# Between the expert steps: pieces of projection, hash and first preparation cut finer and put at other half steps

## The chip, the cores and the metric

The kernel runs on one core of one Trainium2 chip. Its engines are TensorE (PE in the profile), VectorE (DVE), ScalarE (ACT), GpSimd (POOL) and SyncE (SP); each works through its own list of instructions in order and meets the others at semaphores. The metric is the device time of one execution in microseconds, given as the median of several runs.

## The reference, cut to what matters

Two layers are computed, each an attention-like block and a feed-forward block, with a layer norm after every one:

```python
x = L0_attn_x                                        # (2, 1024, 128)
x = _layernorm(x + _L0_attn_ref(x, ...))             # time mix, channel mix
x = _layernorm(x + _L0_ffn_ref(x, ...))              # 8 experts, top 2, capacity 512
x = _layernorm(x + _L1_attn_ref(x, ...))             # 16 heads of 8, hash mask
x = _layernorm(x + _L1_ffn_ref(x, ...))              # 8 dense SwiGLU experts, summed
```

What the change touches is the start of the third line, which is computed between the expert steps of the second. The layer norm's output is projected, and from the projected `qkh` (query and key are the same) come the hash bits and the scores:

```python
qk = hidden_states @ qk_w.T + qk_b; v = hidden_states @ v_w.T + v_b
norms = norm(qkh, axis=-1); max_norm = max(norms, axis=2)         # over the tokens
xk = qkh * (0.75 / max_norm); nk2 = sum(xk * xk)
P = [xk, 0.5 - nk2, 0.5 - nk2 * nk2]; Q = [qkh / norms, 0, 0]
mask = where((Q @ hash_a >= 0)[:, None] == (P @ hash_a >= 0)[None, :], 0, -10000)
probs = softmax(qkh @ qkh.T / sqrt(8) + mask); ctx = probs @ vh
```

## The kernel before, in words

The 2048 tokens are 16 tiles of 128, in 4 chunks of 512; chunks 0 and 1 are the first batch, 2 and 3 the second. The mixture of experts of layer 0 runs in 32 steps q = 8c + e, chunk by chunk and in each chunk expert by expert (`experts`). A step has hidden matmuls (L808: 12 of 128x512, three f16 products for each of four tiles), two ScalarE activations for each tile (L846, L847), a low part on VectorE (L864: h minus its f16 half, four of 128x512), out matmuls (L821: 48 of 128x128) and a gated sum on VectorE (L873: four of 128x128 into `moe`). They are software pipelined by one step. The lists are written out by hand, and in each there are two places a step for other work, the half steps (q, 0) and (q, 1):

```python
# tensor:  hidden_tensor(q + 1); beside(q, 0); out_tensor(q);  beside(q, 1)
# vector:  low_vector(q + 1);    beside(q, 0); out_vector(q);  beside(q, 1)
# scalar:  hidden_scalar(q + 1); beside(q, 0);                 beside(q, 1)
```

Hidden matmuls use four PSUM banks and wait until ScalarE has read a tile (`hh_ready`); out matmuls use banks 4 and 5 in turn and wait for all four low parts of their step (`hl_ready`); ScalarE writes `h32` into a ring of four tiles and waits until the low part of the step before has read the tile. Banks 6 and 7 belong to the pieces in the half steps.

The pieces are those of `project` (pj) and `sides` (pr), for the first batch. When chunk c's eight steps are done, VectorE takes its statistics and norm (`stats`, `norm` L1159), TensorE turns the normed tokens (`turn_x` L1266), ScalarE copies them out (`take_x` L1141), TensorE projects them in two pairs (`qkv` L1275), VectorE adds the bias and writes q and v (`take_qkv` L1176), GpSimd multiplies by the hash vector (`hash_terms` L1130) and VectorE reduces (`reduce_terms` L1185 to L1188). With both chunks there, the largest norm is found: over tokens (`longest_tokens` L1191), turned on TensorE (`turn_longest` L1280), over the rest (`longest_heads` L1197), a root on GpSimd, three diagonal matrices (`scales` L1206), spread over the partitions by a matmul (`spread_scales` L1284) and copied (`take_scales` L1211). Then the bits (`bits_first` L1223 to L1227, `bits_last` L1232 to L1238), counted by a matmul (`counts` L1290) that gives the correction for heads with all bits alike (`lift` L1244). Then `prepare` and `write_sides` lay out both sides of the first group's score matmuls (L1369, L1317 to L1329), which TensorE turns in two halves, each through banks 6 and 7 (`turn_sides` L1383); VectorE copies each half out (`take_q` L1375, `take_k` L1379). A second half is turned only when `kT_ready` says that the first has left the banks. The second batch goes through the same functions in layer 1 (`attend`), between attention steps. Layer 1 begins after all engines have ended layer 0.

Of the kernel before, what the change touches and what calls it, by code (L numbers as in the profile page):

```python
# [21 lines left out]
E = 8  # L22
# [5 lines left out]
DH = C // HEADS  # L28
# [866 lines left out]
def layer0_rest(nc, g, a, pj, pr):  # L895

    with ExitStack() as ctx:
# [30 lines left out]
        @block.scalar  # L928
        def _(act):
            cm.scalar(act)  # L930
            ro.scalar(act)

            def beside(act, q, part):
                ro.beside_scalar(act, q, part)
                for c in range(CPB):
                    if (q, part) == ((c + 1) * E + 2, 0):
                        pj.take_x(act, c, pb[:, 6, :])

            pb = g.pb
            ex.scalar(act, beside)  # L940

        @block.vector
        def _(dve):
            pb = g.pb
            cm.vector(dve)
            ro.vector(dve)

            def beside(dve, q, part):
                ro.beside_vector(dve, q, part)
                if part == 0:  # L950
                    return
                if q == 5:
                    pj.take_weights(dve, pb[:, 6, :], pb[:, 7, :])
                for c in range(CPB + 1):
                    q0 = (c + 1) * E
                    if q == q0 - 1:
                        dve.wait_ge(ex.out_used, q + 1)
                        pj.stats(dve, c)
                    if q == q0:
                        pj.norm(dve, c)  # L960
                    if c == CPB:
                        continue
                    if q == q0 + 3:
                        pj.take_qkv(dve, c, 0, pb[:, 7, :])
                    if q == q0 + 4:
                        pj.take_qkv(dve, c, 1, pb[:, 6, :])
                    if q == q0 + 5:
                        pj.reduce_terms(dve, c)
                if q == 2 * E + 5:
                    pj.longest_tokens(dve, 0)  # L970
                if q == 2 * E + 6:
                    pj.longest_heads(dve, 0, pb[:, 7, :])
                if q == 3 * E:
                    pj.scales(dve, 0)
                if q == 3 * E + 1:
                    pj.take_scales(dve, 0, pb[:, 7, :])
                    pj.bits_first(dve, 0)
                if q == 3 * E + 2:
                    pj.bits_last(dve, 0)
                if q == 3 * E + 3:  # L980
                    pj.lift(dve, 0, pb[:, 7, :])
                if q == 3 * E + 4:
                    pr.prepare(dve, 0)
                if q == 3 * E + 5:
                    pr.take_q(dve, 0, 0, pb[:, 6, :])
                    pr.take_k(dve, 0, 0, pb[:, 7, :])
                if q == 3 * E + 6:
                    pr.take_q(dve, 0, 1, pb[:, 6, :])
                    pr.take_k(dve, 0, 1, pb[:, 7, :])

            ex.vector(dve, beside)

        @block.tensor
        def _(pe):
# [4 lines left out]
            def beside(pe, q, part):  # L999
# [5 lines left out]
                for c in range(CPB):  # L1005
                    q0 = (c + 1) * E
                    if (q, part) == (q0 + 1, 1):
                        pj.turn_x(pe, c, pb[:, 6, :])
                    if (q, part) == (q0 + 3, 0):
                        pj.qkv(pe, c, 0, pb[:, 7, :])  # L1010
                    if (q, part) == (q0 + 3, 1):
                        pj.qkv(pe, c, 1, pb[:, 6, :])
                if (q, part) == (2 * E + 6, 0):
                    pj.turn_longest(pe, 0, pb[:, 7, :])
                if (q, part) == (3 * E + 1, 0):
                    pj.spread_scales(pe, 0, pb[:, 7, :])
                if (q, part) == (3 * E + 3, 0):
                    pj.counts(pe, 0, pb[:, 7, :])
                if (q, part) == (3 * E + 5, 0):
                    pe.wait_ge(pj.n1_ready, 1)  # L1020
                    pr.turn_sides(pe, 0, 0, pb[:, 6, :], pb[:, 7, :])
                if (q, part) == (3 * E + 6, 0):
                    pe.wait_ge(pr.kT_ready, 1)
                    pr.turn_sides(pe, 0, 1, pb[:, 6, :], pb[:, 7, :])
# [4 lines left out]
def project(nc, g, a, ctx):  # L1029
# [198 lines left out]

    def bits_last(dve, b):
        go = link(dve)  # L1230
        for i, part in enumerate((nsq2, tmp)):
            go(nc.vector.tensor_scalar(flat(part), flat(part), -1.0, 0.5, ALU.mult, ALU.add))  # L1232
            go(nc.vector.tensor_scalar(flat(part), flat(part), bcast[:, 2 * C + DH + i:2 * C + DH + i + 1], None, ALU.mult))
        go(nc.vector.tensor_tensor(flat(tmp), flat(tmp), flat(nsq2), ALU.add))
        go(nc.vector.tensor_tensor(flat(pk), flat(pk), flat(tmp), ALU.add))
# [57 lines left out]
    stage.take_x, stage.stats, stage.norm, stage.take_weights, stage.take_qkv = take_x, stats, norm, take_weights, take_qkv  # L1293
    stage.reduce_terms, stage.longest_tokens, stage.longest_heads = reduce_terms, longest_tokens, longest_heads
    stage.scales, stage.take_scales, stage.bits_first, stage.bits_last, stage.lift = scales, take_scales, bits_first, bits_last, lift
    stage.turn_weights, stage.turn_x, stage.qkv, stage.turn_longest = turn_weights, turn_x, qkv, turn_longest
# [15 lines left out]

def write_sides(nc, g, G, qs, ks, scaled, go, ready, with_lift, scale=DH ** -0.5):

# [5 lines left out]
    if with_lift:  # L1320
        nc.vector.tensor_copy(side_rows(qs, 2, 1).bitcast(F32R), one_group(g.lift, G))
    go(nc.vector.tensor_copy(side_rows(ks, 4, DH).bitcast(F32R), one_group(g.q, G)))
    nc.vector.tensor_copy(side_rows(ks, 4 + DH, DH), side_rows(ks, 4, DH))
    nc.vector.tensor_tensor(side_rows(ks, 4 + 2 * DH, DH), one_group(g.q, G), side_rows(ks, 4, DH), ALU.subtract)
# [3 lines left out]
    nc.vector.tensor_tensor(side_rows(qs, 4 + DH, DH), flat, side_rows(qs, 4, DH), ALU.subtract)  # L1328
    nc.vector.tensor_copy(side_rows(qs, 4 + 2 * DH, DH), side_rows(qs, 4, DH)).then_inc(ready, 1)  # L1329


def sides(nc, g, ctx):
# [29 lines left out]

    def prepare(dve, G):

        if G == 0:
            dve.wait_ge(cleared, 7)
        else:
            dve.wait_ge(k_turned, 2 * G)
        nc.vector.tensor_copy(va[:, G % 2, :, :, 0:DH].rearrange("p t h d -> p (t h) d"), one_group(g.v, G))  # L1369
        write_sides(nc, g, G, qs, ks, scaled, chain(dve, prep_step, steps), prep_ready, True,  # L1370
                    g.calm[:, 0:1] if G < HG else DH ** -0.5)

# [22 lines left out]
    def turn_sides(pe, G, half, q_ps, k_ps):  # L1395
        turn_q(pe, G, half, q_ps)
        turn_k(pe, G, half, k_ps)

    stage.clear, stage.prepare, stage.take_q, stage.take_k = clear, prepare, take_q, take_k
    stage.turn_q, stage.turn_k, stage.turn_sides = turn_q, turn_k, turn_sides  # L1400
# [174 lines left out]
def attend(nc, g, a, m, ctx, pj, pr, rescued, following):  # L1575
# [87 lines left out]
    def vector(dve):  # L1663
# [42 lines left out]
        def second_half(G):  # L1706
# [12 lines left out]
            if G == 2:  # L1719
                pj.bits_first(dve, 1)  # L1720
                pj.bits_last(dve, 1)

# [602 lines left out]
```

## Time and profile before

| what | value |
|---|---|
| median of 3 runs | 883.46 us (883.13 to 883.49) |
| the profiled execution's own time | 883.16 us |
| its span, mean granted clock of TensorE | 881.4 us, 0.94 |
| busy: PE, DVE, ACT, POOL | 752.0, 560.0, 598.9, 73.8 us |
| instructions | 15125 |

The span runs from the first to the last instruction that the profiler recorded; the execution's own time has some 1.8 us around it. Matmuls overlap, so a busy TensorE is one that always has a matmul in flight. The granted clock is the share of the full 2.4 GHz that TensorE was given. The expert steps take the stretch from about 166 to 354 us.

### The profile page before, as it was taken

How to read it: one execution, taken by the hardware profiler on the slowest of the kernel's cores; microseconds unless marked ns; L12 is line 12 of the kernel's file. 1: busy time of each engine (PE TensorE's matmuls, PEld its weight loads, DVE VectorE, ACT ScalarE, POOL GpSimd, SP SyncE). 2: the span in 40 equal slices, each digit the busy share in tenths (PEclk: the TensorE clock that was granted, in tenths of full speed). 3: DMA queues.
4: the chain of work that ended last, by engine and by line, in shares of the span. 5: the costliest groups of instructions: out<-in, count | busy, mean ns of one | idle time of the engine just before them, and what ended most of it. 6: DMA issues, size and time to landing. Idle time of an engine off the chain costs nothing.

```text
span 881.4 us, 15125 instructions
## 1 busy us (share of the span) xinstructions
PE 752.0 (85%) x5283; PEld 376.0 (43%) x5283; DVE 560.0 (64%) x1186; ACT 598.9 (68%) x929; POOL 73.8 (8%) x75
## 2 busy tenths in 40 slices
PE   3541686899999989798998699888999999999996
PEld 1211465577777666332232122222444444444442
DVE  1998697667787898534554223342766777776775
ACT  5322432578898886799998799999565555565553
POOL 2415314000010100100000000000000000000000
PEclk9665797799999999999999799999999999999999
DMA  7000000000000000211011101000000000000000
GB/s 236 16 0 27 1 1 7 0 1 2 2 1 2 2 1 1 73 36 37 1 37 36 39 1 38 1 1 1 1 0 1 1 12 1 1 13 1 1 13 13
DMA packets 18108, 14.49 MB, mean 16 GB/s; under 512 B 1094, under 2 KB 14841, under 8 KB 18041
## 3 DMA queue, kind: packets, MB, share of 16 engines
q1 hardware_dynamic: 18040, 13.60, 5.2%
q8 instruction: 42, 0.69, 0.4%
q14 instruction: 26, 0.21, 0.1%
HBM read 12.55 MB, written 1.05 MB: 15 GB/s over the span
## 4 chain that ended last, share of the span: by engine, by line
PE 32%; ACT 14%; issue 10%; DVE 3%; POOL 0%; DVEq 0%; POOLq 0%; ACTq 0%
ACT ex_scores L1643 13%; PE pb L2117 13%; PE pb L2103 7%; PE pb L1781 5%; PE pb L1755 3%; PE pb L1383 2%; DVE fd_hl L2050 1%; PE pb L1739 1%; PE pb L1275 1%; DVE fd_stats L1937 0%; DVE moe L2042 0%; ACT ex_scores L2019 0%; DVE moe L1947 0%; DVE w1l L1672 0%; DVE x L1666 0%
## 5 line engine op out<-in xcount | busy, mean ns | idle before, releaser
L1643 ACT ACTIVATE ex_scores<-pb 128x1024 f32<-128x1024 f32 x256 | 239.0, 1066 | 20.1 <-PE pb L1755 18.0
L2019 ACT ACTIVATE ex_scores<-pb 128x512 f32<-128x512 f32 x128 | 76.4, 597 | 107.0 <-PE pb L2117 107.0
L1781 PE MATMUL pb<-ex_scores,va 128*32 128x512 f32 x1024 | 137.7, 611 | 0.4 <-ACT ex_scores L1643 0.4
L2057 DVE SCALAR_TENSOR_TENSOR ex_scores<-pb,ex_scores 128x512 f32<-128x512 f32 x128 | 88.5, 691 | 74.1 <-PE pb L2117 60.8
L846 ACT ACTIVATE h<-pb,cols 128x512 f32<-128x512 f32 x128 | 89.6, 700 | 40.1 <-issue 17.4
L864 DVE TENSOR_TENSOR hl<-h,hh 128x512 f16<-128x512 f32 x128 | 87.4, 706 | 32.4 <-ACT hh L847 31.5
L2117 PE MATMUL pb<-xh,w1h 128*128 128x512 f16 x256 | 97.0, 379 | 0.0
L2117 PE MATMUL pb<-xl,w1h 128*128 128x512 f16 x256 | 97.0, 379 | 0.0
L2117 PE MATMUL pb<-xh,w1l 128*128 128x512 f16 x256 | 97.0, 379 | 0.0
L1755 PE MATMUL pb<-qT,kT 32*128 32x512 f32 x512 | 66.1, 504 | 30.3 <-ACT ex_scores L1643 22.7
L821 PE MATMUL pb<-w0h,hh 128*128 128x128 f16 x512 | 89.7, 222 | 2.2 <-DVE hl L864 2.2
L847 ACT ACTIVATE hh<-pb,cols 128x512 f16<-128x512 f32 x128 | 90.1, 704 | 0.0
L821 PE MATMUL pb<-w0h,hl 128*128 128x128 f16 x512 | 89.7, 222 | 0.0
L821 PE MATMUL pb<-w0l,hh 128*128 128x128 f16 x512 | 89.7, 222 | 0.0
L2050 DVE TENSOR_TENSOR fd_hl<-ex_scores,fd_hh 128x512 f16<-128x512 f32 x128 | 87.2, 681 | 0.1
L2013 ACT ACTIVATE fd_hh<-ex_scores 128x512 f16<-128x512 f32 x128 | 79.6, 622 | 0.9 <-DVE ex_scores L2057 0.9
L1755 PEld LDWEIGHTS pb<-qT,kT 32*128 32x128 f32 x512 | 25.3, 185 | 107.6 <-ACT ex_scores L1643 82.8
L821 PEld LDWEIGHTS pb<-w0h,hh 128*128 128x128 f16 x512 | 50.9, 99 | 5.5 <-DVE hl L864 2.7
L821 PEld LDWEIGHTS pb<-w0l,hh 128*128 128x128 f16 x512 | 50.9, 99 | 3.0
L2103 PE MATMUL pb<-fd_hh,w1h 128*128 128x512 f16 x128 | 48.6, 380 | 3.5 <-DVE fd_hl L2050 3.1
L821 PEld LDWEIGHTS pb<-w0h,hl 128*128 128x128 f16 x512 | 51.0, 100 | 0.0
L808 PE MATMUL pb<-xh,w0h 128*128 128x512 f16 x128 | 49.5, 387 | 0.0
(268 smaller groups left out, 1085.0 us busy)
## 6 DMA issues: line engine op xcount, KB each, us to landing
raw<-in_L_ffn_w_dram SPq DMA_DIRECT2D x16, 256.0 KB, 5.7
at_raw<-in_L_ffn_Wg_dram SPq DMA_DIRECT2D x8, 256.0 KB, 2.7
at_raw<-in_L_ffn_Wu_dram SPq DMA_DIRECT2D x8, 256.0 KB, 3.2
at_raw<-in_L_ffn_Wd_dram SPq DMA_DIRECT2D x8, 256.0 KB, 3.9
x<-in_L_attn_x_dram SPq DMA_DIRECT2D x4, 256.0 KB, 3.2
out_dram<-moe SPq DMA_DIRECT2D x4, 256.0 KB, 2.3
w_k<-in_L_attn_W_key_dram SPq DMA_DIRECT2D x1, 256.0 KB, 2.8
w_v<-in_L_attn_W_value_dram SPq DMA_DIRECT2D x1, 256.0 KB, 3.2
```

The lines of the kernel that those rows point to most:

```text
L821: last = nc.tensor.matmul(out_bank(q)[:, tok], lhs[:, q % 2, k, tok], rhs[:, e, w2], start=(k == 0 and j == 0), stop=(k == HC - 1 and j == 2))
L846: nc.scalar.activation(h32[:, k, :], hid_bank(k), ACT.Relu, scale=1.0 / W_SCALE, bias=b1)
L847: nc.scalar.activation(hh[:, q % 2, k, :], hid_bank(k), ACT.Relu, scale=1.0 / W_SCALE, bias=b1).then_inc(hh_ready, 1)
L864: nc.vector.tensor_tensor(hl[:, q % 2, k, :], h32[:, k, :], hh[:, q % 2, k, :], ALU.subtract).then_inc(hl_ready, 1)
L1643: nc.scalar.activation(ex[:, u % EXB, 2 * pair:2 * pair + 2, :], slot(n), ACT.Exp).then_inc(exp_done, 1)
L1755: nc.tensor.matmul(slot(u * PAIRS + pair)[:, i, :], kT[part, G % 2, kt * P:(kt + 1) * P], qT[part, G % 2, half * CH:(half + 1) * CH], star ...
L1781: last = nc.tensor.matmul(pv_bank(half)[h * AUG:(h + 1) * AUG, :], va[:, G % 2, kt, h, :], ex[:, u % EXB, h, :], start=(kt == 0), stop=(kt ...
L2013: nc.scalar.activation(hh[:, k, :], h32[:, k % 2, :], ACT.Copy).then_inc(hh_ready, 1)
L2050: nc.vector.tensor_tensor(hl[:, k, :], h32[:, k % 2, :], hh[:, k, :], ALU.subtract).then_inc(hl_ready, 1)
L2057: nc.vector.scalar_tensor_tensor(out=h32[:, k % 2, :], in0=up_ps(k), scalar=1.0 / W_SCALE, in1=silu[:, k % 2, :], op0=ALU.mult, op1=ALU.mu ...
L2103: last = nc.tensor.matmul(sum_ps(c), w[:, bass.ds(e, 1), wd], h[:, k, :], start=False, stop=False, skip_group_check=True)
L2117: last = nc.tensor.matmul(ps, lhs[:, bass.ds(e, 1), w], rhs[:, x], start=(i == 0), stop=(i == 2))
```

## The change

The pieces keep their instructions. Two functions are cut in two: of `bits_last` the first four instructions become `bits_mid`, and `prepare` (with `write_sides`) becomes `prepare_first`, up to the first rounded copy of the key side, and `prepare_last`. The places move as follows (chunk c has q0 = 8(c + 1)); what isn't in the table stays.

| piece, engine | before | after |
|---|---|---|
| `turn_x`, TensorE | (q0 + 1, 1) | (q0 + 1, 0) |
| `take_x`, ScalarE | (q0 + 2, 0) | (q0 + 1, 1) |
| `qkv` pair 0 and 1, TensorE | (q0 + 3, 0), (q0 + 3, 1) | (q0 + 2, 0), (q0 + 2, 1) |
| `take_qkv` pair 0 and 1, VectorE | (q0 + 3, 1), (q0 + 4, 1) | (q0 + 2, 1), (q0 + 3, 1) |
| `reduce_terms`, VectorE | (q0 + 5, 1) | (q0 + 4, 1) |
| `longest_tokens`, VectorE | (21, 1) | (21, 0) |
| `turn_longest`, TensorE | (22, 0) | (21, 1) |
| `scales`, VectorE | (24, 1) | (24, 0) |
| `spread_scales`, TensorE | (25, 0) | (24, 1) |
| `take_scales`, VectorE | (25, 1) | (25, 0) |
| `bits_first`, VectorE | (25, 1) | (25, 1) |
| `bits_mid`, `bits_last`, VectorE | (26, 1), both | (26, 0), (26, 1) |
| `prepare_first`, `prepare_last`, VectorE | (28, 1), both | (28, 0), (28, 1) |
| `turn_sides` halves 0 and 1, TensorE | (29, 0), (30, 0) | (29, 1), (30, 1) |
| `take_q`, `take_k` halves 0 and 1, VectorE | (29, 1), (30, 1) | (30, 0), (31, 0) |

The diff, without the lists of names that stages export:

```diff
@@ -933,7 +933,7 @@
             def beside(act, q, part):
                 ro.beside_scalar(act, q, part)
                 for c in range(CPB):
-                    if (q, part) == ((c + 1) * E + 2, 0):
+                    if (q, part) == ((c + 1) * E + 1, 1):
                         pj.take_x(act, c, pb[:, 6, :])
 
             pb = g.pb
@@ -947,44 +947,47 @@
 
             def beside(dve, q, part):
                 ro.beside_vector(dve, q, part)
-                if part == 0:
-                    return
-                if q == 5:
+                if (q, part) == (5, 1):
                     pj.take_weights(dve, pb[:, 6, :], pb[:, 7, :])
                 for c in range(CPB + 1):
                     q0 = (c + 1) * E
-                    if q == q0 - 1:
+                    if (q, part) == (q0 - 1, 1):
                         dve.wait_ge(ex.out_used, q + 1)
                         pj.stats(dve, c)
-                    if q == q0:
+                    if (q, part) == (q0, 1):
                         pj.norm(dve, c)
                     if c == CPB:
                         continue
-                    if q == q0 + 3:
+                    if (q, part) == (q0 + 2, 1):
                         pj.take_qkv(dve, c, 0, pb[:, 7, :])
-                    if q == q0 + 4:
+                    if (q, part) == (q0 + 3, 1):
                         pj.take_qkv(dve, c, 1, pb[:, 6, :])
-                    if q == q0 + 5:
+                    if (q, part) == (q0 + 4, 1):
                         pj.reduce_terms(dve, c)
-                if q == 2 * E + 5:
+                if (q, part) == (2 * E + 5, 0):
                     pj.longest_tokens(dve, 0)
-                if q == 2 * E + 6:
+                if (q, part) == (2 * E + 6, 1):
                     pj.longest_heads(dve, 0, pb[:, 7, :])
-                if q == 3 * E:
+                if (q, part) == (3 * E, 0):
                     pj.scales(dve, 0)
-                if q == 3 * E + 1:
+                if (q, part) == (3 * E + 1, 0):
                     pj.take_scales(dve, 0, pb[:, 7, :])
+                if (q, part) == (3 * E + 1, 1):
                     pj.bits_first(dve, 0)
-                if q == 3 * E + 2:
+                if (q, part) == (3 * E + 2, 0):
+                    pj.bits_mid(dve, 0)
+                if (q, part) == (3 * E + 2, 1):
                     pj.bits_last(dve, 0)
-                if q == 3 * E + 3:
+                if (q, part) == (3 * E + 3, 1):
                     pj.lift(dve, 0, pb[:, 7, :])
-                if q == 3 * E + 4:
-                    pr.prepare(dve, 0)
-                if q == 3 * E + 5:
+                if (q, part) == (3 * E + 4, 0):
+                    pr.prepare_first(dve, 0)
+                if (q, part) == (3 * E + 4, 1):
+                    pr.prepare_last(dve, 0)
+                if (q, part) == (3 * E + 6, 0):
                     pr.take_q(dve, 0, 0, pb[:, 6, :])
                     pr.take_k(dve, 0, 0, pb[:, 7, :])
-                if q == 3 * E + 6:
+                if (q, part) == (3 * E + 7, 0):
                     pr.take_q(dve, 0, 1, pb[:, 6, :])
                     pr.take_k(dve, 0, 1, pb[:, 7, :])
 
@@ -1004,22 +1007,22 @@
                     pj.turn_weights(pe, pb[:, 6, :], pb[:, 7, :])
                 for c in range(CPB):
                     q0 = (c + 1) * E
-                    if (q, part) == (q0 + 1, 1):
+                    if (q, part) == (q0 + 1, 0):
                         pj.turn_x(pe, c, pb[:, 6, :])
-                    if (q, part) == (q0 + 3, 0):
+                    if (q, part) == (q0 + 2, 0):
                         pj.qkv(pe, c, 0, pb[:, 7, :])
-                    if (q, part) == (q0 + 3, 1):
+                    if (q, part) == (q0 + 2, 1):
                         pj.qkv(pe, c, 1, pb[:, 6, :])
-                if (q, part) == (2 * E + 6, 0):
+                if (q, part) == (2 * E + 5, 1):
                     pj.turn_longest(pe, 0, pb[:, 7, :])
-                if (q, part) == (3 * E + 1, 0):
+                if (q, part) == (3 * E, 1):
                     pj.spread_scales(pe, 0, pb[:, 7, :])
                 if (q, part) == (3 * E + 3, 0):
                     pj.counts(pe, 0, pb[:, 7, :])
-                if (q, part) == (3 * E + 5, 0):
+                if (q, part) == (3 * E + 5, 1):
                     pe.wait_ge(pj.n1_ready, 1)
                     pr.turn_sides(pe, 0, 0, pb[:, 6, :], pb[:, 7, :])
-                if (q, part) == (3 * E + 6, 0):
+                if (q, part) == (3 * E + 6, 1):
                     pe.wait_ge(pr.kT_ready, 1)
                     pr.turn_sides(pe, 0, 1, pb[:, 6, :], pb[:, 7, :])
 
@@ -1226,11 +1229,14 @@
         go(nc.vector.tensor_tensor(flat(tmp), flat(nsq2), flat(nsq2), ALU.mult))
         go(nc.vector.tensor_tensor(pk, of_batch(qa, b), per_head(heads_of(scb[:, b, 0, :])), ALU.mult))
 
-    def bits_last(dve, b):
+    def bits_mid(dve, b):
         go = link(dve)
         for i, part in enumerate((nsq2, tmp)):
             go(nc.vector.tensor_scalar(flat(part), flat(part), -1.0, 0.5, ALU.mult, ALU.add))
             go(nc.vector.tensor_scalar(flat(part), flat(part), bcast[:, 2 * C + DH + i:2 * C + DH + i + 1], None, ALU.mult))
+
+    def bits_last(dve, b):
+        go = link(dve)
         go(nc.vector.tensor_tensor(flat(tmp), flat(tmp), flat(nsq2), ALU.add))
         go(nc.vector.tensor_tensor(flat(pk), flat(pk), flat(tmp), ALU.add))
         nc.vector.tensor_scalar(flat(hk), flat(pk), 0.0, None, ALU.is_ge).then_inc(hk_ready, 1)
@@ -1310,7 +1317,7 @@
     return buf[:, :, :, lo:lo + n].rearrange("p t h d -> p (t h) d")
 
 
-def write_sides(nc, g, G, qs, ks, scaled, go, ready, with_lift, scale=DH ** -0.5):
+def write_sides_first(nc, g, G, qs, ks, scaled, go, with_lift, scale=DH ** -0.5):
 
 
     flat = scaled[:, :, :, :].rearrange("p t h d -> p (t h) d")
@@ -1320,6 +1327,12 @@
     if with_lift:
         nc.vector.tensor_copy(side_rows(qs, 2, 1).bitcast(F32R), one_group(g.lift, G))
     go(nc.vector.tensor_copy(side_rows(ks, 4, DH).bitcast(F32R), one_group(g.q, G)))
+
+
+def write_sides_last(nc, g, G, qs, ks, scaled, go, ready, with_lift):
+
+
+    flat = scaled[:, :, :, :].rearrange("p t h d -> p (t h) d")
     nc.vector.tensor_copy(side_rows(ks, 4 + DH, DH), side_rows(ks, 4, DH))
     nc.vector.tensor_tensor(side_rows(ks, 4 + 2 * DH, DH), one_group(g.q, G), side_rows(ks, 4, DH), ALU.subtract)
     if with_lift:
@@ -1327,6 +1340,11 @@
     go(nc.vector.tensor_copy(side_rows(qs, 4, DH).bitcast(F32R), flat))
     nc.vector.tensor_tensor(side_rows(qs, 4 + DH, DH), flat, side_rows(qs, 4, DH), ALU.subtract)
     nc.vector.tensor_copy(side_rows(qs, 4 + 2 * DH, DH), side_rows(qs, 4, DH)).then_inc(ready, 1)
+
+
+def write_sides(nc, g, G, qs, ks, scaled, go, ready, with_lift):
+    write_sides_first(nc, g, G, qs, ks, scaled, go, with_lift)
+    write_sides_last(nc, g, G, qs, ks, scaled, go, ready, with_lift)
 
 
 def sides(nc, g, ctx):
@@ -1360,15 +1378,22 @@
         nc.gpsimd.memset(ks[:, :, :, 2:4], 1.0).then_inc(cleared, 1)
         nc.gpsimd.memset(va[:, :, :, :, DH:DH + 1], 1.0).then_inc(cleared, 1)
 
-    def prepare(dve, G):
+    def prepare_first(dve, G):
 
         if G == 0:
             dve.wait_ge(cleared, 7)
         else:
             dve.wait_ge(k_turned, 2 * G)
         nc.vector.tensor_copy(va[:, G % 2, :, :, 0:DH].rearrange("p t h d -> p (t h) d"), one_group(g.v, G))
-        write_sides(nc, g, G, qs, ks, scaled, chain(dve, prep_step, steps), prep_ready, True,
-                    g.calm[:, 0:1] if G < HG else DH ** -0.5)
+        write_sides_first(nc, g, G, qs, ks, scaled, chain(dve, prep_step, steps), True,
+                          g.calm[:, 0:1] if G < HG else DH ** -0.5)
+
+    def prepare_last(dve, G):
+        write_sides_last(nc, g, G, qs, ks, scaled, chain(dve, prep_step, steps), prep_ready, True)
+
+    def prepare(dve, G):
+        prepare_first(dve, G)
+        prepare_last(dve, G)
 
     def take_q(dve, G, half, ps):
         dve.wait_ge(q_turned, 2 * G + half + 1)
@@ -1718,6 +1744,7 @@
                 pj.longest_tokens(dve, 1)
             if G == 2:
                 pj.bits_first(dve, 1)
+                pj.bits_mid(dve, 1)
                 pj.bits_last(dve, 1)
 
         for G in range(NG):
```

## Rows read from the trace of the kernel before

**Rows 1.** windows: us, busy PE, PEld, DVE, ACT, POOL, PEclk, DMA, GB/s

```profile
174.00:354.00 180.00, 173.52 (x1927) 127.88 (x1925) 142.79 (x357) 144.14 (x245) 8.25 (x6) 1.00 0.01 2
...
166.27:171.50 5.23, 5.23 (x49) 5.04 (x49) 2.61 (x4) 3.37 (x7) 0.00 (x0) 0.50 0.01 2
...
359.82:363.20 3.38, 3.38 (x16) 1.35 (x8) 0.00 (x0) 2.38 (x4) 0.00 (x0) 0.50 0.49 165
```

**Rows 2.** timeline of TensorE: start, us, line, operation, [idle before and releaser]

```profile
298.47 0.28 PE L1280 MATMUL pb<-ident,pj_mx 128*16 128x128 f32 x1 [1.91 <-DVE pj_mx L1191]
...
315.53 0.30 PE L1284 MATMUL pb<-pj_diag,pj_ones 16*128 16x48 f32 x1 [0.97 <-DVE pj_diag L1206]
...
327.96 0.38 PE L1290 MATMUL pb<-moe,pj_ones 128*128 128x128 f32 x1 [1.37 <-DVE moe L1236]
...
341.08 0.30 PE L1383 MATMUL pb<-ident,qs 128*128 128x128 f32 x1 [2.09 <-DVE qs L1329]
...
350.79 0.22 PE L821 MATMUL pb<-w0h,hl 128*128 128x128 f16 x1
...
351.07 0.23 PE L821 MATMUL pb<-w0h,hh 128*128 128x128 f16 x1
```

**Rows 3.** timeline of TensorE, edges of hidden and out matmuls

```profile
220.79 0.22 PE L821 MATMUL pb<-w0h,hl 128*128 128x128 f16 x1
...
220.84 0.38 PE L808 MATMUL pb<-xh,w0h 128*128 128x512 f16 x1
...
223.43 0.22 PE L821 MATMUL pb<-w0h,hh 128*128 128x128 f16 x1
...
226.11 0.61 PE L1266 MATMUL pb<-ident,x 128*128 128x128 f32 x4
...
254.69 0.38 PE L808 MATMUL pb<-xh,w0h 128*128 128x512 f16 x1
...
311.80 0.38 PE L808 MATMUL pb<-xh,w0h 128*128 128x512 f16 x1
...
344.66 0.38 PE L808 MATMUL pb<-xh,w0h 128*128 128x512 f16 x1
```

**Rows 4.** timeline of VectorE, steps 8, 14, 21 and 24

```profile
221.84 1.12 DVE L873 SCALAR_TENSOR_TENSOR moe<-pb,gate_down,moe 128x128 f32<-128x128 f32 x4
...
222.88 1.11 DVE L1159 TENSOR_SCALAR x<-moe,pj_mv,pj_rs 128x128 f32<-128x128 f32 x4
...
256.06 1.12 DVE L873 SCALAR_TENSOR_TENSOR moe<-pb,gate_down,moe 128x128 f32<-128x128 f32 x4
...
298.03 0.38 DVE L1191 TENSOR_REDUCE pj_mx<-pj_nsq 128x16 f32<-128x128 f32 x1
...
312.80 1.12 DVE L873 SCALAR_TENSOR_TENSOR moe<-pb,gate_down,moe 128x128 f32<-128x128 f32 x4
...
314.98 0.50 DVE L1206 TENSOR_SCALAR pj_diag<-ident,pj_colv 16x16 f32<-16x16 f32 x3
```

**Rows 5.** timeline of VectorE, steps 25 and 26

```profile
318.77 1.13 DVE L873 SCALAR_TENSOR_TENSOR moe<-pb,gate_down,moe 128x128 f32<-128x128 f32 x4 [0.62 <-PE pb L821]
...
321.94 1.90 DVE L864 TENSOR_TENSOR hl<-h,hh 128x512 f16<-128x512 f32 x3
...
324.23 0.69 DVE L864 TENSOR_TENSOR hl<-h,hh 128x512 f16<-128x512 f32 x1 [0.39 <-ACT hh L847]
...
324.84 1.12 DVE L873 SCALAR_TENSOR_TENSOR moe<-pb,gate_down,moe 128x128 f32<-128x128 f32 x4
```

**Rows 6.** timeline of VectorE, steps 28 to 30

```profile
340.65 0.29 DVE L1329 COPY qs<-qs 128x256 f32<-128x256 f32 x1
...
345.90 0.68 DVE L1375 CAST qT<-pb 128x512 fp32r<-128x512 f32 x1
...
346.50 0.68 DVE L1379 CAST kT<-pb 128x512 fp32r<-128x512 f32 x1
...
350.32 0.69 DVE L864 TENSOR_TENSOR hl<-h,hh 128x512 f16<-128x512 f32 x1 [0.46 <-ACT hh L847]
```

More of the change, by code:

```diff
@@ L1294, in project @@
     stage.reduce_terms, stage.longest_tokens, stage.longest_heads = reduce_terms, longest_tokens, longest_heads
+    stage.bits_mid = bits_mid
     stage.scales, stage.take_scales, stage.bits_first, stage.bits_last, stage.lift = scales, take_scales, bits_first, bits_last, lift
@@ L1397, in turn_sides @@
         turn_k(pe, G, half, k_ps)
+    stage.prepare_first, stage.prepare_last = prepare_first, prepare_last
     stage.clear, stage.prepare, stage.take_q, stage.take_k = clear, prepare, take_q, take_k
```

## The prediction

> **What bounds the kernel now.** I began with the page's shares by engine and its chain of work that ended last. The chain names lines of the second layer almost alone, so it says nothing on the stage that the change touches; that stage I read from the windows view and then from TensorE's own timeline. From 174 to 354 us TensorE is busy for 173.52 of 180 us at a granted clock of 1.00, that is at 2.4 GHz, while VectorE has 142.79 and ScalarE 144.14 [rows 1]. TensorE is the bound there, and 6.48 us of idle time is all that a better placement can win. Nearly all of it is four waits, each in front of one of the small pieces: 1.91, 0.97, 1.37 and 2.09 us, all released by VectorE, and a fifth of 0.22 (350.79 to 351.07, where the matmuls around it stand 0.06 apart) before the last out matmuls [rows 2]. A wait costs 0.16 more than its idle time, since a matmul in a full queue starts 0.16 to 0.17 before the modelled end of the one ahead (220.79 + 0.22 against 220.84) [rows 3]. So the five cost 2.07, 1.13, 1.53, 2.25 and 0.22: 7.20 us.
>
> Two lengths do the rest. A step is 2.59 us of hidden matmuls (220.84 to 223.43) and 2.68 of out matmuls (to 226.11), 5.27 together [rows 3]. And VectorE stands behind: it has finished the low part of step q+1, and so reaches its first place in step q, 1.00 us after TensorE could start the hidden matmuls of step q+2 (221.84 against 220.84, and 312.80 against 311.80), 1.37 us after where a reduction stood in the step ahead (256.06 against 254.69) [rows 3, 4]. The low parts wait for ScalarE there (0.39 before 324.23), so this lag comes back in each step. Only just after a wait of TensorE is it gone: at 318.77 VectorE itself had waited 0.62 for TensorE's out matmuls, and started 0.20 after the slot (0.04 after their modelled end) [rows 5].
>
> **The change part by part.** No instruction is added or removed; only places change. So each term is a wait of TensorE after, less the one before. A signal from VectorE reaches TensorE in 0.05 to 0.06 us (298.03 + 0.38 to 298.47; 314.98 + 0.50 to 315.53) [rows 2, 4].
>
> *Turning the normed tokens*, steps 9 and 17: from behind the out matmuls to in front of them, with the norm on VectorE left where it was. The norm of step 8 ends at 222.88 + 1.11 = 223.99 [rows 4]; TensorE now asks at 223.43 instead of 226.11 [rows 3] and gets it at 224.04. That is 0.61 of wait where 2.12 us of cover stood, and twice, for the two chunks: **+1.22**. Bounds: 0 if the norm came 0.8 us earlier, as after a wait of TensorE, and 1.11 each if the whole norm had to be waited for. I take the row itself. ScalarE's copy of the turned tokens, the projection matmuls, their evictions and the reductions all move up by one half step or a whole one, together: TensorE asks for the copy only after another 2.59 us of hidden matmuls, and GpSimd's product keeps its whole step between eviction and reduction. I put these at 0, with 0 to 0.7 (one VectorE pass) as bounds.
>
> *Turning the largest norms*, from in front of out 22 to behind out 21. The reduction over tokens now stands right behind a low part and in front of the gated sum, in the step after the second chunk's reductions, which is the situation of 256.06 in the first chunk: lag 1.37, the reduction 0.38, the signal 0.06 [rows 4]. TensorE waits 1.81 instead of 2.07: **-0.26**. With the lag of 0.20 it would be 0.64.
>
> *Spreading the scales*, from in front of out 25 to behind out 24; the three diagonal writes go ahead of the gated sum and the norm. They start with the lag, at 312.80, take 0.50 (the row of 314.98) and signal in 0.05, while TensorE asks at 311.80: 1.55 instead of 1.13, **+0.42** [rows 3, 4]. Being half a step earlier costs TensorE more than VectorE gains. With the lag of 0.20 it would be 0.75.
>
> *Bits in three pieces.* Taking the scales goes ahead of gated sum 25, the middle bits ahead of gated sum 26, but the count on TensorE still stands in front of out 27. Between the low part of step 27 and the hash bit VectorE does the same instructions as before in another order (324.84 to the count at 327.96), so the split itself gives nothing [rows 2, 5]. The cost is upstream: before, TensorE's wait at out 25 had let VectorE catch up, and gated sum 25 ran at lag 0.20. Now it runs at 1.00, so scales, gated sum and first bits (318.77 to 321.94) end 0.80 later. The four low parts, 0.61 apart (324.23 to 324.84), then start at 322.74 and run back to back to 325.16, where they ended for the next at 324.84: **+0.32** [rows 5]. Bounds 0 and 0.80.
>
> *First preparation.* It is cut around gated sum 28 but ends after the same work, at 340.65 + 0.29 = 340.94 [rows 6]. TensorE had asked at 341.08 - 2.25 = 338.83; it now asks behind out 29, at 341.51, and waits for nothing: -2.25 [rows 2]. But the second half needs the banks emptied, and the two copies that empty them move from step 29 to the first place of step 30, behind the low part of step 31. That ends for the next instruction at 350.32 + 0.61 = 350.93, 6.27 after the step's first hidden matmul at 344.66 [rows 3, 6]. The copies take 1.28 (345.90 to 346.50 + 0.68), the signal 0.06, so 7.61; TensorE asks at 5.27. It waits 2.34, and the fifth wait of 0.22 goes, as the low part is long done by then. Together **-0.13**. With the lag of 0.20 the wait would be 1.54.
>
> The sum is 1.22 - 0.26 + 0.42 + 0.32 - 0.13 = +1.57 us. The profiled execution took 883.16 us; the median of the three runs is 883.46, 0.30 above it. So 884.73 on the profiled scale, **885.0** as a median, 0.18% more than before. The second layer starts behind gated sum 31 in both, and nothing in it changes order.
>
> **Rivals.**
> *VectorE keeps up* (faster). If TensorE's waits let VectorE run at lag 0.20 everywhere, as at 318.77, the waits are 0 for both token turns, 0.64, 0.75, 1.53, 0 and 1.54: 4.46 against 7.20, so -2.7 and 880.7. Against it: step 24 is at 1.00 again (312.80), two steps behind the wait of 298.47 [rows 2, 4]. It decides whether ScalarE's pace is left behind for longer than one step.
> *The waits go altogether* (faster). Each result would be there before it is asked for: -7.2, 876.3. For it speaks only that the two sides are asked for half a step later; tokens, norms and scales are asked for earlier.
> *The clock falls in the last wait* (slower). The rows hold 1.00 through idle stretches of 1.91 and 2.09 [rows 1, 2], but 0.50, 1.2 GHz, from 359.82 to 363.20, just behind the change of layers, where TensorE had been idle and then only partly busy. The new wait of 2.34 is longer than any in the stage, and 48 out matmuls follow it with little else. At 0.50 such a block took 5.23 (166.27 to 171.50) instead of 2.68 [rows 1, 3]: +2.55 on top of the forecast, 887.6. The mechanism is one place, step 30, and decides when TensorE's pause there is read as idle.
> The Trainium skill (TensorE: Matmul & The Clock Gate, Part 1: The HAM clock gate) says that idleness of TensorE takes the clock to half and that the chip's check on it runs free of the kernel's start; by that rule the fall could come in some executions only, and the rows of 359.82 agree that it exists, while none here shows it for a pause of 2.3 us.
>
> **How the numbers follow.** The forecast has 0.73, and spreads by about 0.8 us to both sides, from the lags (1.00 or 1.37) and the 0.80 of the bits. What this kernel's measurement can tell from no change is 0.2%, 1.77 us, so 881.7 to 885.2 counts as no change; the forecast lies just inside, and I give 0.45 of its 0.73 to no change and 0.28 to slower. VectorE keeping up has 0.07, no waits at all 0.04, the clock 0.10. What is left, 0.06, is half no change and half slower. Faster 0.11, no change 0.48, slower 0.41. The range leaves out no-waits, most of the keeping up and the clock's full price: 882.4 to 886.9; the forecast's own is 884.2 to 885.8.
>
> **What would show it.** Right: in the trace after, two new waits of about 0.6 on the norm ahead of the out matmuls of steps 9 and 17; about 1.8 before turning the largest norms, 1.55 before the scales, 1.85 before the counts; no wait before the first sides and about 2.3 on the copy of the keys before the second; TensorE's idle time in the stage near 7.8 us by the windows view (six waits that cost 8.77, less 0.16 each). Wrong: token turns without a wait (then the first term falls), VectorE's first places starting less than 0.5 behind TensorE's slot, a second sides wait under 1.5, or a granted clock below 1.00 between 174 and 356.

## The result

The changed kernel takes 886.72 us (median of 13 runs, 884.80 to 887.64); the one before, beside it, 883.91 (13 runs). The ratio is 1.0024, with a 95% interval of 1.0015 to 1.0033, that is 2.1 us more (1.3 to 2.9); the two medians alone are 2.8 apart. The forecast was 885.0, 1.57 us more, in a range of 882.4 to 886.9.

### The profile page after: what moved, and what is told of

The parts are those of the page before. It is cut to its first block, busy times and chain, and to the rows that moved or that the text cites. A ratio compares the mean times of both kernels' runs of the same rounds, so it can differ in the third digit from the quotient of the medians.

```text
span 884.1 us, 15126 instructions
## 1 busy us (share of the span) xinstructions
PE 751.4 (85%) x5283; PEld 377.1 (43%) x5283; DVE 559.4 (63%) x1186; ACT 599.3 (68%) x929; POOL 74.3 (8%) x75
## 4 chain that ended last, share of the span: by engine, by line
PE 32%; ACT 13%; issue 10%; DVE 3%; POOL 0%; DVEq 0%; POOLq 0%; ACTq 0%
PE pb L2144 13%; ACT ex_scores L1669 13%; PE pb L2130 7%; PE pb L1808 6%; PE pb L1782 3%; PE pb L1408 2%; DVE fd_hl L2077 1%; PE pb L1766 1%; PE pb L1281 1%; DVE fd_stats L1964 0%; ACT ex_scores L2046 0%; DVE moe L2069 0%; DVE moe L1974 0%; DVE w1l L1698 0%; DVE ex_scores L2084 0%
```

## The profile after

The profiled execution took 885.84 us. TensorE's timeline after the change shows its waits in the places forecast. The rows have start, duration, line, operation and the idle time before; lines are those of the changed file (L1272 turns the normed tokens, L1286 the largest norms, L1290 spreads the scales, L1296 counts, L1408 turns the sides):

```profile
223.28 0.30 PE L1272 MATMUL pb<-ident,x 128*128 128x128 f32 x1 [0.54 <-DVE x L1162]
...
268.40 0.30 PE L1272 MATMUL pb<-ident,x 128*128 128x128 f32 x1 [0.55 <-DVE x L1162]
...
296.23 0.28 PE L1286 MATMUL pb<-ident,pj_mx 128*16 128x128 f32 x1 [1.66 <-DVE pj_mx L1194]
...
313.70 0.30 PE L1290 MATMUL pb<-pj_diag,pj_ones 16*128 16x48 f32 x1 [1.39 <-DVE pj_diag L1209]
...
329.04 0.38 PE L1296 MATMUL pb<-moe,pj_ones 128*128 128x128 f32 x1 [1.69 <-DVE moe L1242]
...
342.59 0.28 PE L1408 MATMUL pb<-ident,qs 128*128 128x128 f32 x1
...
351.08 0.33 PE L1408 MATMUL pb<-ident,qs 128*128 128x128 f32 x1 [2.18 <-DVE kT L1404]
```

Against [rows 2]: the token turn, which had no wait, has 0.54 (0.55 in step 17); the norms have 1.66 for 1.91, the scales 1.39 for 0.97, the counts 1.69 for 1.37; the first sides start at 342.59 straight behind the out matmuls where 2.09 stood; and 2.18 stands in front of the second sides, which had none. With 0.16 each that is 0.70, 0.71, 1.82, 1.55, 1.85 and 2.34, 8.97 us for the 7.20 of before: **+1.77**.

VectorE's timeline holds the other ends of these waits (norm, reduction over tokens, diagonals, first of the four low parts of step 27, end of the preparation, the two copies):

```profile
222.03 1.10 DVE L1162 TENSOR_SCALAR x<-moe,pj_mv,pj_rs 128x128 f32<-128x128 f32 x4
...
295.80 0.37 DVE L1194 TENSOR_REDUCE pj_mx<-pj_nsq 128x16 f32<-128x128 f32 x1
...
313.16 0.49 DVE L1209 TENSOR_SCALAR pj_diag<-ident,pj_colv 16x16 f32<-16x16 f32 x3
...
323.50 2.50 DVE L864 TENSOR_TENSOR hl<-h,hh 128x512 f16<-128x512 f32 x4
...
341.73 0.29 DVE L1342 COPY qs<-qs 128x256 f32<-128x256 f32 x1
...
349.74 0.68 DVE L1400 CAST qT<-pb 128x512 fp32r<-128x512 f32 x1
...
350.34 0.68 DVE L1404 CAST kT<-pb 128x512 fp32r<-128x512 f32 x1
```

The norm ends at 223.13, the copies at 350.34 + 0.68 = 351.02. The stage is best measured from the first out matmul of step 2 to the end of the last one. Until then both kernels run the same instructions; even so that part took 182.76 us before and 181.91 after, and up to 183.58 in the profiles below, so the whole spans say less than the stage. The windows view (stretch, its length, busy PE, PEld, DVE, ACT, POOL, PEclk, DMA, GB/s) of the kernel before gives that stretch and the rest of its span:

```profile
182.76:353.93 171.17, 164.76 (x1846) 121.90 (x1844) 136.97 (x343) 137.06 (x233) 8.25 (x6) 1.00 0.01 2
...
353.93:881.40 527.47, 481.13 (x2933) 184.37 (x2933) 287.70 (x614) 389.99 (x527) 13.19 (x14) 0.98 0.05 15
```

And of the kernel after, with the last 48 out matmuls and the part of them at the lower clock:

```profile
181.91:356.48 174.57, 166.57 (x1846) 123.74 (x1844) 136.81 (x343) 137.25 (x233) 8.65 (x6) 0.99 0.01 2
...
352.01:356.48 4.47, 4.47 (x50) 4.29 (x47) 1.24 (x3) 0.00 (x0) 0.00 (x0) 0.62 0.00 0
...
352.14:355.50 3.36, 3.36 (x35) 3.36 (x33) 1.11 (x2) 0.00 (x0) 0.00 (x0) 0.50 0.00 0
...
356.48:884.10 527.62, 481.79 (x2933) 184.58 (x2933) 287.72 (x614) 390.22 (x527) 13.19 (x14) 0.98 0.05 15
...
588.00:602.00 14.00, 10.47 (x84) 3.15 (x84) 6.31 (x18) 12.46 (x15) 1.02 (x1) 1.00 0.00 0
```

174.57 against 171.17 is **+3.40**, not +1.77. The difference is in the last out matmuls: 352.01 to 356.48, 4.47 us where such a block takes 2.84 (2.68 and the tail of the last matmul). From 352.14 to 355.50 the granted clock was 0.50, 1.2 GHz; TensorE had waited from 348.90 to 351.08 ahead of it. That is the rival on the clock, to which the prediction gave 0.10. The rest of the span is alike, 527.62 and 527.47. The whole spans are 2.7 apart: 3.40 in the stage, 0.15 behind it, less the 0.85 ahead of it.

## The experiments

Theory W: the change is worth the difference of TensorE's waits, each set by how far VectorE stands behind. Rival C: the fall of the clock adds about as much again. "Stage" below is the stretch from the first out matmul of step 2 to the end of the last one, read in the one profiled execution of each kernel.

| kernel | stage, us | less before | waits: W's sum less before | median, us | ratio to before (95%) |
|---|---|---|---|---|---|
| before | 171.17 | | | 883.91 | |
| changed | 174.57 | +3.40 | +1.77 | 886.72 | 1.0024 (1.0015 to 1.0033) |
| changed, again | 174.57 | +3.40 | +1.77 | 886.55 | 1.0028 (1.0017 to 1.0040) |
| turns back | 171.46 | +0.29 | +0.35 | 883.94 | 0.9996 (0.9985 to 1.0006) |
| sides back | 173.06 | +1.89 | +1.90 | 885.87 | 1.0021 (1.0011 to 1.0032) |
| busy wait | 172.92 | +1.75 | +1.77 | 886.65 | 1.0029 (1.0017 to 1.0042) |
| own banks | 170.78 | -0.39 | -0.57 | 884.26 | 1.0003 (0.9993 to 1.0013) |
| asked later | 169.32 | -1.85 | -1.60 | 883.97 | 0.9997 (0.9984 to 1.0010) |
| only turns | 172.60 | +1.43 | +1.40 | 887.21 | 1.0032 (1.0021 to 1.0042) |
| no waits | 164.40 | -6.77 | -6.90 | 877.36 | 0.9919 (0.9901 to 0.9936) |
| cuts undone | 174.50 | +3.33 | +1.77 | 887.08 | 1.0046 (1.0030 to 1.0062) |

W's sum starts from the waits measured in the changed kernel, 1.77, and takes off or adds what the expectation of each run names. In the two columns of differences W holds within 0.25 us in all rows but three: the changed kernel, its repetition and the one without the cuts, and these three profiled executions are the ones whose clock fell in step 30. The timed runs are a coarser measure: ratio less one, times 884, differs from the stage's difference by -1.3 to +1.6 us over these rows.

**The changed kernel again.** No edit.

> The changed kernel once more, to see whether the fall of the clock behind the last wait belongs to it. Theory W (waits alone): TensorE's six waits in the expert steps come again, 0.70, 0.70, 1.82, 1.55, 1.85 and 2.34 us, 8.96 against 7.20 before, so +1.75 us whatever the clock does. Rival C (clock): the granted clock falls to 0.50 behind the wait of 2.34 in step 30, the 48 out matmuls take about 4.4 us instead of 2.84, and this comes again in each execution, for +3.4 us in all. If the fall comes in some executions only, between +1.75 and +3.4.

The six waits came again and so did the fall, in the profiled execution; for the timed ones only a mean clock is on record. The windows view, stage and the lower clock behind the last wait:

```profile
183.58:358.15 174.57, 166.57 (x1846) 123.76 (x1844) 136.82 (x343) 137.25 (x233) 8.65 (x6) 0.99 0.01 2
...
353.90:357.20 3.30, 3.30 (x35) 3.30 (x32) 1.03 (x2) 0.00 (x0) 0.00 (x0) 0.50 0.00 0
```

**Turns back.** The turn of the tokens behind the out matmuls again:

```diff
-                    if (q, part) == (q0 + 1, 0):
+                    if (q, part) == (q0 + 1, 1):
                         pj.turn_x(pe, c, pb[:, 6, :])
```

> The turn of the normed tokens goes back behind the out matmuls of steps 9 and 17; all else as changed. W: both waits of 0.70 go to 0 and no other wait changes, so 1.40 us less than the changed kernel, 0.35 above the one before (ratio about 1.0004 without a fall of the clock). C: the last wait stays at 2.34, so whatever the clock costs stays too. A rival that has the turns hidden by ScalarE or VectorE anyway: no difference to the changed kernel.

The two waits are gone and the others stand (waits view: who waited for whom, total, times, longest):

```profile
PE pb L1408 <- DVE kT L1404: 2.2, 1, 2.2
...
PE pb L1296 <- DVE moe L1242: 1.7, 1, 1.7
...
PE pb L1286 <- DVE pj_mx L1194: 1.6, 1, 1.6
...
PE pb L1290 <- DVE pj_diag L1209: 1.4, 1, 1.4
```

W is right on the stage. C's half of the expectation failed in an instructive way: the last wait is still there, 2.17, but the clock did not fall behind it. The windows view of the last out matmuls, and of a stretch in the second layer:

```profile
350.60:353.45 2.85, 2.85 (x50) 2.67 (x47) 1.25 (x3) 0.00 (x0) 0.00 (x0) 1.00 0.00 0
...
591.20:598.00 6.80, 6.37 (x32) 1.86 (x32) 2.91 (x4) 4.82 (x6) 0.00 (x0) 0.50 0.00 0
```

So the same wait was followed by a fall at one place and by none 1.40 us earlier. And the clock fell elsewhere, at the change from attention to the feed-forward block, which the changed kernel passed at 1.00 (588.00 to 602.00 above). The median is 2.6 us below that of the changed kernel's repetition, 1.40 by the waits; in the profiles the stage is 3.1 shorter and the rest 1.0 longer than in the changed kernel.

**Sides back.** Preparation, turns and copies of the sides at the places of before:

```diff
-                if (q, part) == (3 * E + 4, 0):
+                if (q, part) == (3 * E + 4, 1):
                     pr.prepare_first(dve, 0)
-                if (q, part) == (3 * E + 6, 0):      # take_q, take_k, half 0
+                if (q, part) == (3 * E + 5, 1):
-                if (q, part) == (3 * E + 7, 0):      # half 1
+                if (q, part) == (3 * E + 6, 1):
-                if (q, part) == (3 * E + 5, 1):      # turn_sides half 0
+                if (q, part) == (3 * E + 5, 0):
-                if (q, part) == (3 * E + 6, 1):      # half 1
+                if (q, part) == (3 * E + 6, 0):
```

> The preparation and both turns of the sides and their copies go back to the places of before; all else as changed. W: the last wait (2.34) goes, the first sides wait comes back at 2.25 and the wait of 0.22 before the last out matmuls too: 0.13 more than the changed kernel. C: with no wait just in front of the last 48 out matmuls the clock stays at 1.00 there, their time falls from 4.47 to 2.84 in the profile, and the kernel is up to 1.5 us faster than the changed one.

The windows view:

```profile
182.59:355.65 173.06, 165.12 (x1846) 121.99 (x1844) 136.90 (x343) 137.06 (x233) 8.64 (x6) 1.00 0.01 2
```

The stage is 173.06, 0.12 above what the waits alone make of the changed kernel (171.17 + 1.77 = 172.94; 0.13 was expected) and 1.5 below its profile: moving the sides won next to nothing by itself, as the term of -0.13 says, and put a pause ahead of the last block, where the clock then fell in three of three profiles. The median is 0.7 us below that of the changed kernel, less than the intervals can tell apart.

**Busy wait.** Ten matmuls in the last wait, into bank 0 (the line that exports `hh_ready` is left out here and below):

```diff
                 if (q, part) == (3 * E + 6, 1):
+                    pe.wait_ge(ex.hh_ready, 4 * 31 + 1)
+                    for i in range(10):
+                        nc.tensor.matmul(pb[:, 0, :], g.w0h[:, 0, 0:P], g.xh[:, 0:CH], start=True, stop=True)
                     pe.wait_ge(pr.kT_ready, 1)
```

> The changed kernel with ten matmuls of 128x512 f16 in front of the wait on the copies in step 30, into a bank that is free there and whose result nobody reads: 10 x 0.216 = 2.16 us of work in a wait of 2.34. W: the wait ends when it ended, since VectorE's copies end it, so no difference to the changed kernel in an execution without a fall. C: TensorE is not idle, the granted clock stays at 1.00, the 48 out matmuls take 2.84 instead of 4.47, and the stage is 1.6 us shorter than in the profile of the changed kernel.

The windows view: stage, last out matmuls, rest of the span, and a stretch of the second layer:

```profile
183.24:356.16 172.92, 167.09 (x1856) 123.03 (x1854) 136.81 (x343) 137.25 (x233) 8.65 (x6) 1.00 0.01 2
...
353.50:356.16 2.66, 2.66 (x48) 2.49 (x45) 1.06 (x2) 0.00 (x0) 0.00 (x0) 1.00 0.00 0
...
356.16:885.30 529.14, 484.31 (x2934) 184.66 (x2933) 287.76 (x614) 390.31 (x527) 13.21 (x14) 0.98 0.05 15
...
595.80:599.20 3.40, 3.40 (x16) 0.99 (x16) 2.39 (x2) 2.46 (x4) 0.00 (x0) 0.51 0.00 0
```

The block runs at 1.00 and the stage is 1.65 shorter, so the fall does come from TensorE's pause. But the median, 886.65, is that of the changed kernel. In this execution the rest of the span took 529.14 instead of 527.62, with a fall at 595.80 that the changed kernel's profile did not have. That this late fall is the price of the filled wait is not shown: the kernel without the cuts, below, has both the fall in step 30 and a late one. Why the median did not move stays open.

**Own banks.** The second half of the sides through banks 0 and 1:

```diff
                 if (q, part) == (3 * E + 7, 0):
-                    pr.take_q(dve, 0, 1, pb[:, 6, :])
-                    pr.take_k(dve, 0, 1, pb[:, 7, :])
+                    pr.take_q(dve, 0, 1, pb[:, 0, :])
+                    pr.take_k(dve, 0, 1, pb[:, 1, :])
...
                 if (q, part) == (3 * E + 6, 1):
-                    pe.wait_ge(pr.kT_ready, 1)
-                    pr.turn_sides(pe, 0, 1, pb[:, 6, :], pb[:, 7, :])
+                    pe.wait_ge(ex.hh_ready, 4 * 31 + 2)
+                    pr.turn_sides(pe, 0, 1, pb[:, 0, :], pb[:, 1, :])
```

> The changed kernel with the second half of the sides turned into PSUM banks 0 and 1, which are free there, in place of 6 and 7: it no longer waits for the copies of the first half. W: the wait of 2.34 goes, nothing else changes, so 2.34 less than the changed kernel without a fall, 0.6 below the one before. C: with no wait in front of the last out matmuls the clock stays at 1.00 there, and the stage is about 4.0 us shorter than in the profile of the changed kernel (2.34 and 1.6).

The windows view, stage and its end:

```profile
182.31:353.09 170.78, 164.90 (x1846) 122.05 (x1844) 136.29 (x343) 137.06 (x233) 8.65 (x6) 1.00 0.01 2
...
346.50:353.09 6.59, 6.49 (x105) 6.08 (x103) 5.20 (x12) 2.95 (x6) 0.00 (x0) 1.00 0.00 0
```

The last wait is gone (of the stage's waits only the token turns, norms, scales and counts are left in the waits view, and TensorE idles for 0.10 in the second row) and the clock stayed up: 3.79 less than the changed kernel's stage, where 4.0 was expected. The median fell by 2.3 to 2.5 only; the rest of the span took 529.7 in the profile.

**Asked later.** TensorE's places for norms and scales half a step on:

```diff
-                if (q, part) == (2 * E + 5, 1):
+                if (q, part) == (2 * E + 6, 0):
                     pj.turn_longest(pe, 0, pb[:, 7, :])
-                if (q, part) == (3 * E, 1):
+                if (q, part) == (3 * E + 1, 0):
                     pj.spread_scales(pe, 0, pb[:, 7, :])
```

> The changed kernel with TensorE asking half a step later for the largest norms (in front of out 22) and the scales (in front of out 25), VectorE's places as changed. W: the norms are ready 1.81 and the scales 1.55 us after the end of the out matmuls before, TensorE asks 2.59 after it, so both waits go to 0. VectorE then no longer falls behind or catches up elsewhere; the wait for the counts changes by less than 0.4. In all about 3.4 us less waiting than the changed kernel. Against it, the reading that a result asked for later is late anyway since VectorE falls back by as much as TensorE gains: no difference.

The waits view:

```profile
PE pb L1408 <- DVE kT L1404: 2.2, 1, 2.2
...
PE pb L1296 <- DVE moe L1242: 1.4, 1, 1.4
...
PE pb L1272 <- DVE x L1162: 1.1, 2, 0.5
```

Norms and scales wait for nothing any more, and the wait for the counts fell from 1.69 to 1.4, its value before the change [rows 2]. In step 25 VectorE's first place (L1214) now starts 0.55 behind TensorE's hidden matmuls (316.87 against 316.32), in the changed kernel 1.01 (320.34 against 319.33). So the 0.32 does hang on VectorE's lag in step 25, where the prediction put it. But the lag shrank without a wait of TensorE to catch up in; what shrank it is not shown.

The last wait of 2.2 has no fall behind it here either. The stage is 1.85 below the one before, the median the same: again the rest took longer, 529.1. The windows view has the stage, and the last rise of the clock before it with what follows; then the same rise in the changed kernel:

```profile
182.19:351.51 169.32, 164.70 (x1846) 122.02 (x1844) 136.66 (x343) 137.06 (x233) 8.64 (x6) 1.00 0.01 2
...
166.50:169.75 3.25, 2.58 (x25) 2.59 (x26) 2.60 (x5) 3.25 (x7) 0.00 (x0) 0.50 0.01 3
...
169.85:357.00 187.15, 179.04 (x1982) 131.96 (x1980) 147.81 (x375) 148.65 (x251) 9.64 (x7) 1.00 0.02 6
...
166.00:171.20 5.20, 5.20 (x47) 5.00 (x45) 2.08 (x3) 2.80 (x6) 0.00 (x0) 0.50 0.00 2
...
171.25:352.10 180.85, 172.85 (x1894) 126.88 (x1894) 142.46 (x356) 144.85 (x245) 8.65 (x6) 1.00 0.01 2
```

The rise comes 10.7 us before the stage begins in the changed kernel and 12.4 here, in a part that no edit touches. Counted from it, the last wait begins at 177.5 to 177.7 us in the three profiles with a fall behind it, at 176.1 in turns back and at 175.8 here, with none. No execution of the changed schedule with the rise at 12.4 was profiled, so three of three does not show that the fall comes in each.

**Only turns.** The kernel before with the one edit, `(q0 + 1, 1)` to `(q0 + 1, 0)` for `turn_x`.

> The kernel before with one part of the change alone: the turn of the normed tokens in front of the out matmuls of steps 9 and 17. W: two waits of 0.70 appear, on the norm, and the other five stay at 7.20: 1.40 us more than the kernel before. Rival: later waits shrink by as much, since VectorE gets the time to catch up; then no difference.

The waits view, with the lines of the kernel before:

```profile
PE pb L1383 <- DVE qs L1329: 2.1, 1, 2.1
...
PE pb L1280 <- DVE pj_mx L1191: 1.9, 1, 1.9
...
PE pb L1290 <- DVE moe L1236: 1.4, 1, 1.4
...
PE pb L1266 <- DVE x L1159: 1.1, 2, 0.5
...
PE pb L1284 <- DVE pj_diag L1206: 1.0, 1, 1.0
```

Two new waits, the others as they were: +1.43 in the stage, and slower as a whole, 1.0032, that is 2.8 us. The move of the token turns alone costs 1.43 in the stage; in this profile the rest, 529.2, is 1.8 longer as well, and that this comes from the move is not shown.

**No waits.** On top of turns back and own banks, in short:

```text
 tensor:  turn_longest  (21, 1) -> (22, 0);  spread_scales (24, 1) -> (24, 0)
 vector:  longest_heads (22, 1) -> (22, 0);  scales (24, 0) -> (23, 0);  take_scales (25, 0) -> (24, 0)
 vector:  bits_first (25, 1) -> (25, 0);  bits_mid (26, 0) -> (25, 1);  bits_last (26, 1) -> (26, 0)
```

> The rule turned round: every piece asks at least half a step behind VectorE's result. Turn of the tokens as before; largest norms in front of out 22 and finished there on VectorE; scales at (23, 0), spread at (24, 0), taken at (24, 0); bits at (25, 0), (25, 1) and (26, 0); counts, first preparation and first sides as changed; second sides through banks 0 and 1. W: all six waits fall below 0.2 in sum 0.3, so about 8.6 us less waiting than the changed kernel and 6.9 less than the one before: ratio about 0.992. Rivals: VectorE, with more work in steps 24 to 26, delays a low part and the out matmuls wait for it instead (ratio 0.994 to 0.998); or the clock falls somewhere later and takes up to 2 us back.

The windows view of its stage:

```profile
183.49:347.89 164.40, 164.29 (x1846) 122.03 (x1844) 135.65 (x343) 137.28 (x233) 8.25 (x6) 1.00 0.01 2
```

TensorE is busy for 164.29 of 164.40 us. 877.36 us, 0.9919 of the kernel before, is faster than both; here the stage's 6.77 arrive whole (7.2 by the ratio times 884, 7.0 by the medians).

**Cuts undone.** The middle bits at (26, 1), the first preparation at (28, 1).

> The changed kernel with the two cuts undone and every other place kept: the middle bits stand with the last ones at (26, 1), the first preparation whole at (28, 1). W: VectorE does the same work between its low part and the result TensorE asks for, in another order, so the wait for the counts stays at 1.85, the first sides still wait for nothing, and the stage from the out matmuls of step 2 on is as long as in the changed kernel, 172.9 us without a fall of the clock. Rival: the cuts carry the change, and without them the wait for the counts grows by the 1.16 us of the middle bits.

The waits are those of the changed kernel; the waits view has one for the sides, the second half's, and 1.7 for the counts:

```profile
PE pb L1408 <- DVE kT L1404: 2.2, 1, 2.2
...
PE pb L1296 <- DVE moe L1242: 1.7, 1, 1.7
```

The stage is 174.50 with the same fall, by the windows view, which also has the rest of the span and a late fall:

```profile
182.07:356.57 174.50, 166.57 (x1846) 123.75 (x1844) 136.74 (x343) 137.06 (x233) 8.64 (x6) 0.99 0.01 2
...
352.40:355.70 3.30, 3.30 (x35) 3.30 (x33) 0.94 (x2) 0.00 (x0) 0.00 (x0) 0.50 0.00 0
...
356.57:885.60 529.03, 484.47 (x2933) 185.25 (x2933) 287.56 (x614) 390.31 (x527) 13.19 (x14) 0.97 0.05 15
...
594.80:601.50 6.70, 6.29 (x32) 1.79 (x32) 2.89 (x4) 4.73 (x6) 0.00 (x0) 0.50 0.00 0
```

So the cutting has no part in the result; the places do. And with the changed kernel's places and stage the rest took 529.03 here and 527.62 there, so a late fall comes also where the stage won nothing.

## Why the prediction was right, and where it was off

- *The bound and the lag.* Right: in every profile the stage followed TensorE's waits to within 0.25 us as long as the clock held, and in the changed kernel the lags of 1.00 or 1.37 on VectorE gave the waits.
- *Token turns*, +1.22: right in kind, +1.41 measured. The signal took 0.15 (223.13 to 223.28) where the prediction used 0.05; it had a 0.14 before it in [rows 2, 6], 340.94 to 341.08, and did not use it.
- *Largest norms* -0.26, measured -0.25; *scales* +0.42, measured +0.42; *bits and counts* +0.32, measured +0.32; *sides* -0.13, measured -0.13. The cut alone is worth nothing, as said.
- *The clock.* The mis-sized step. The prediction gave the fall behind the last wait 0.10, and named a granted clock below 1.00 between 174 and 356 as a sign of being wrong; the sign came, in all three profiled executions of this schedule (the changed kernel twice, and without its cuts). Its price was put at 2.55 and is 1.63, since the clock came back before the block was through.
- *Nothing in the second layer changes*: its order doesn't, but its time does, 527.5 to 529.7 in these profiles: 527.8 at most in the four that passed the change from attention to feed-forward at 1.00, 528.6 at least in the seven whose clock fell there.
- *The sum.* 1.57 was forecast; waits of 1.77 lie in the interval of 1.3 to 2.9, and 3.40 lies above it. But the repetition gives 2.5 (1.5 to 3.5), which holds both, and the kernel without the cuts 4.1 (2.7 to 5.5, from 5 runs), which holds only the 3.40; so the timed runs do not say how often the fall in step 30 comes. Whether it sets the 1.7 us between 885.0 and 886.7 stays open: filling the wait removed it from the stage and not from the median.
- *Luck.* The median lies in the range but above the forecast's own 884.2 to 885.8; 0.45 of that is the median of the kernel before, 883.46 in three runs and 883.91 in thirteen. A fall in every execution at the price of 2.55 would have made 883.46 + 1.77 + 2.55 = 887.8, outside the range. So the range owes its hold in part to a fall that is cheaper, or rarer, than it was priced.

The Trainium skill (TensorE: Matmul & The Clock Gate, Part 1: The HAM clock gate) says that the check on TensorE's activity runs free of the kernel. The runs agree in so far as the same wait, 2.17 to 2.18, was followed by 0.50 in three profiled executions and by 1.00 in two where it lay elsewhere behind the last rise of the clock (asked later, above).

## What to carry to other kernels

Where one engine is the bound and others feed it small results, write down how long after the bound engine's slot each result is there, and ask at the first slot behind that: asking half a step early costs the bound engine the whole remainder, and cutting the producer finer changed nothing here, where all its pieces still stood in front of the result. A result that must leave a bank before the next may enter it is a wait too; another bank removed it here. And a stall ahead of dense work can cost more than its length: here 2.34 and, in three profiles, 1.63 on the 48 matmuls behind it.

## What the hardware showed that I had not expected

The clock also falls hundreds of microseconds behind the stage, and not in each execution: at the change from attention to feed-forward, untouched by any edit, the granted clock was 1.00 in the profiles of the two kernels compared and about 0.50 in others (595.80 and 591.20 above). The part of the span behind the stage took 527.5 and 527.6 us in those two and between 527.5 and 529.7 in the rest, with the order of its instructions unchanged. What decides on this fall is not shown: with the places of the changed kernel it was missing in two profiles and there in a third. Single runs of the kernel before range over 881.5 to 886.5 us, so a gain of that size in a profile is not yet one in the median.
